# Products for dt with x as the moving operand, 512 columns at once, and transposes back to tokens

## The diff under test

x becomes the moving operand of the products: for each half of the tokens, 4 x 3 matmuls of 512 columns put heads on partitions in a bank `tr[i]`. ScalarE copies each bank to the new tensor `dtT`, and 8 transposes by the identity write it with tokens on partitions to the banks `dtp`, where VectorE reads it as before. The two copies stand ahead of the exponential of `A_log` on ScalarE, and the counts of the semaphore `products` are moved on.

```diff
-        names = ("pre", "mag", ..., "decay", "rest")
+        names = ("pre", "mag", ..., "decay", "rest", "dtT")
-        DT_PRODUCT, SUMS, TURNED = 1, 2, 3
+        DT_PRODUCT, DT_TURNED, SUMS, TURNED = 2, 3, 4, 5
@@ VectorE
-            dve.wait_ge(products, DT_PRODUCT)
+            dve.wait_ge(products, DT_TURNED)
@@ TensorE
             pe.wait_ge(lo_ready, KD + 1)
+            for i in range(2):
+                c = slice(i * SEQ, (i + 1) * SEQ)
+                split3(pe, tr[i][:, :], [((wdt_h[:, k, :], wdt_l[:, k, :]), (K.xh[:, k, c], K.xl[:, k, c])) for k in range(KD)]).then_inc(products, 1)
+            pe.wait_ge(made, 5)
             for t in range(NT):
-                done = split3(pe, dtp[t // 4][:, (t % 4) * H:(t % 4 + 1) * H],
-                              [((K.xh[:, k, t * P:(t + 1) * P], K.xl[:, k, t * P:(t + 1) * P]),
-                                (wdt_h[:, k, :], wdt_l[:, k, :])) for k in range(KD)])
+                pe.wait_ge(hi_ready, KD + 1 + t // 4 + 1)
+                done = pe.transpose(dtp[t // 4][:, (t % 4) * H:(t % 4 + 1) * H], T["dtT"][:, t, :], K.ident[:, :])
             done.then_inc(products, 1)
-
-            pe.wait_ge(made, 5)
@@ ScalarE
                 act.activation(K.xh[:, k, :], x_raw[:, k, :], ACT.Copy).then_inc(hi_ready, 1)
+            for i in range(2):
+                act.wait_ge(products, i + 1)
+                act.activation(half(T["dtT"], i), bank(tr[i]), ACT.Copy).then_inc(hi_ready, 1)
             act.wait_ge(row_full, 48)
```

More of the change, by code:

```diff
@@ L89, in prologue @@
         A = S.sb("A", [P, H])
-        names = ("pre", "mag", "e", "u", "um1", "is1", "lnu", "dt", "am", "Ssum", "Tsum", "expo", "decay", "rest")
+        names = ("pre", "mag", "e", "u", "um1", "is1", "lnu", "dt", "am", "Ssum", "Tsum", "expo", "decay", "rest", "dtT")
         T = {name: S.sb(name, [P, NT, H]) for name in names}
```

## The program it belongs to

```python
x = layernorm(x + ssm(x));  x = layernorm(x + experts(x))
x = layernorm(x + attention(x));  x = layernorm(x + lora(x))
# in ssm:
proj = einsum("bsd,ed->bse", x, in_proj_w)       # its last 128 columns are dt
dt = clip(softplus(proj[..., -128:] + dt_bias), 0, 100)
A_dt = dt * (-exp(A_log))                        # then sums along chunks of 128 tokens,
                                                 # exponentials of them, and the scan itself
```

## The kernel as it stood

| what | before |
|---|---|
| time, median of 3 runs (lowest, highest) | 2976.13 us (2974.08, 2977.84) |
| the profiled execution's own time / its span | 2968.85 us / 2967.0 us |
| TensorE busy over the span | 2809.9 us (95%) |
| VectorE / ScalarE / GpSimd busy | 1833.7 / 1764.8 / 1264.3 us |
| mean granted TensorE clock | 0.983 |
| TensorE busy from 0 to 20 us / 20 to 30 / 40 to 50 | 4.80 / 10.00 / 0.00 us |
| granted clock in each of these three | 1.00 / 1.00 / 1.00 |
| ScalarE, 128x512 from a PSUM bank to SBUF (`gh<-gb` in the scan), mean | 596 ns |
| the 8 transposes `tr<-ident,Ssum` of the prologue, at 65.90 us, together | 1.09 us |
| a 128-column fp32r matmul of attention, start to the start of the next (`a_mo`, at 2389.22 and 2389.34 us) | 0.12 us |
| a weight load of fp32r, in the prologue's products / in attention | 333 ns / 188 ns |

### One profiled run, no edit

The page is one execution under the profiler, slowest core; times in us unless marked ns, Lnnn a source line. Parts: engine busy times, 40 slices in busy tenths (PEclk is TensorE's granted clock), DMA queues, the critical chain, the costliest instruction groups (busy, mean ns, idle before and its releaser), DMA issues. The chain is left out here.

```text
span 2967.0 us, 51120 instructions
## 1 busy us (share of the span) xinstructions
PE 2809.9 (95%) x16712; PEld 2234.2 (75%) x16712; DVE 1833.7 (62%) x3154; ACT 1764.8 (59%) x3137; POOL 1264.3 (43%) x1226
## 2 busy tenths in 40 slices
PE   3599999999999999999999977999999999999997
PEld 3477777777777777777777766888888888888875
DVE  4267767767667667577677655545555555555555
ACT  1387777777777777777877742434444434434433
POOL 0257666667576666666675653111020201111003
PEclk9799999999999999999999988999999999999999
DMA  2322222222221222222222111101010101001001
GB/s 71 109 74 89 74 86 75 74 75 78 90 69 71 74 89 74 89 72 74 82 86 74 58 47 36 36 29 36 21 50 14 50 14 43 29 28 37 20 15 47
DMA packets 65692, 175.20 MB, mean 59 GB/s; under 512 B 15536, under 2 KB 22064, under 8 KB 65456
## 3 DMA queue, kind: packets, MB, share of 16 engines
q1 hardware_dynamic: 65456, 172.32, 16.9%
HBM read 166.98 MB, written 5.31 MB: 58 GB/s over the span
## 5 line engine op out<-in xcount | busy, mean ns | idle before, releaser
L1510 ACT ACTIVATE probs<-a_s,nmax 128x128 f32<-128x128 f32 (+3 forms) x256 | 135.1, 528 | 383.6 <-DVE nmax L1545 383.4
L799 POOL TENSOR_TENSOR M<-srow,cf 128x512 f32<-128x512 f32 x256 | 280.1, 1114 | 102.5 <-DMA srow<-scratch_s_row 102.5
L707 DVE SCALAR_TENSOR_TENSOR hs<-pj,cw,hs 128x511 f32<-128x511 f32 (+2 forms) x384 | 286.0, 745 | 55.7 <-ACT hs L638 46.7
L791 POOL TENSOR_TENSOR yb<-hst,cf 128x512 f32<-128x512 f32 x128 | 142.1, 1110 | 291.1 <-ACT hst L671 269.8
L73 PE MATMUL pj<-xh,whs_h 128*128 128x512 f32 x512 | 213.4, 417 | 43.9 <-POOL whs_l L784 29.7
L73 PE MATMUL pj<-wg_h,xh 128*128 128x512 f32 x512 | 239.9, 469 | 1.4 <-POOL wg_l L784 1.4
L1380 POOL TENSOR_TENSOR awo_l<-araw,awo_h 128x1024 fp32r<-128x1024 f32 x16 | 39.9, 2491 | 468.5 <-ACT awo_h L1376 468.5
L743 DVE TENSOR_TENSOR M<-M,cbm 128x512 f32<-128x512 f32 x256 | 218.1, 852 | 22.4 <-issue 15.0
L73 PE MATMUL ob<-wo_h,gh 128*128 128x512 f32 x512 | 212.8, 416 | 17.6 <-DVE wo_l L715 8.7
L683 ACT ACTIVATE gh<-gb 128x512 fp32r<-128x512 f32 x128 | 76.3, 596 | 220.9 <-PE gb L602 220.8
L1551 DVE TENSOR_TENSOR pT_l<-a_t,pT_h 128x128 fp32r<-128x128 f32 (+3 forms) x256 | 124.3, 486 | 131.3 <-ACT pT_h L1517 131.3
(11 more groups left out here) (270 smaller groups left out, 8378.6 us busy)
## 6 DMA issues: line engine op xcount, KB each, us to landing
srow<-scratch_s_row SPq DMA_DIRECT2D x128, 512.0 KB, 4.8
raw<-in_scan_pieces SPq DMA_DIRECT2D x96, 512.0 KB, 3.3
araw<-in_attention_pieces SPq DMA_DIRECT2D x64, 512.0 KB, 3.2
raw<-in_bc_pieces SPq DMA_DIRECT2D x16, 256.0 KB, 2.6
scratch_coef<-coef SPq DMA_DIRECT2D x1, 2624.0 KB, 9.0
cf<-scratch_coef SPq DMA_DIRECT2D x16, 164.0 KB, 3.9
x_raw<-in_xT SPq DMA_DIRECT2D x1, 2048.0 KB, 8.1
acc<-in_x SPq DMA_DIRECT2D x1, 2048.0 KB, 14.0
```

What stands on the lines that cost most here:

```text
L707: dve.scalar_tensor_tensor(out[:, shift:], bank[:, 0:SEQ - shift], w[:, 3 - shift:4 - shift], out[:, shift:], ALU.mult, ALU.add).then_inc( ...
L791: pool.tensor_tensor(yb[i % 4][:, :, :], hst[i % 2][:, :, :], coef(half, SKIP, 0), ALU.mult).then_inc(skip_ready, 1)
L799: pool.tensor_tensor(M[n % 4][:, :, :], srow[i % 2][:, 4 * a:4 * a + 4, :], cf[half][:, at:at + 4].unsqueeze(2).broadcast_to([P, 4, P]), A ...
L1510: act.activation(probs[i % NZ][:, :], sb_[i % 2][:, 0:width], ACT.Exp, bias=nmax[:, i:i + 1], accum_out=rsum[:, i:i + 1]).then_inc(s_read[ ...
```

## Expected

The prediction took the prologue as serial, with the dt products on its path: 20.6 us shrink to about 8.6 (7.1 products plus 1.5 added), moving the end 12.0 us to about 2964. It forecast 2964.5 us, range 2960.5 to 2968.5.

## Measured

About level: a run takes 0.28% less time than it did.

| what | before | after |
|---|---|---|
| time, median of 10 runs each (lowest, highest) | 2975.78 us (2973.05, 2977.84) | 2967.84 us (2963.81, 2972.25) |
| ratio of the runs, 95% interval | | 0.9972 [0.9963, 0.9981] |
| the profiled execution's own time / its span | 2968.85 / 2967.0 us | 2969.07 / 2967.3 us |
| VectorE's first step on the products (`pre`) | 36.06 us | 24.48 us |
| the scan's first product | 96.67 us | 85.33 us |

The kernel is faster by 0.28%, 7.9 us by the medians. The spans of the two profiles don't show it: the profiled execution of before took 2968.85 us, 4 us less than the fastest of its ten timed runs. So the profiles are compared stretch by stretch, and the gain is taken from the times.

The account below looks back on a forecast made before the run.

Parts of the forecast that it names:

- its sign: Whole kernel: faster by over 0.2%, chance 0.91; within 0.2%, 0.08; slower by over 0.2%, 0.01.
- a clock that doesn't rise during the wide products: Prologue case: 24 wide matmuls at 0.42 us take up to 10.1 us; gain 9 us, end at 2967 us.
- the 96 narrow products take 20.6 us, at the pace of the half clock: Prologue before: 96 matmuls of 128 columns start 0.21 us apart, 20.6 us in all, at half clock.
- the wide products take 7.1 us, with a rise of the clock after 8 of them: Prologue after: first 8 matmuls of 512 columns take 3.4 us, the other 16 take 3.7 us.
- the second copy, four transposes and hand-overs add 1.5 us: Behind the last product: copy 0.6 us, transposes about 0.6, two hand-overs and a drain 0.3; 1.5 us added.
- 12.0 were forecast: Prologue: the step before VectorE's first step shrinks from 20.6 to about 8.6 us, moving the end by 12.0 us.
- what the products save reaches the end almost whole: From prologue to end: a serial chain follows and the rest is the same, so the end moves by 12.0 us.
- The rival, that the clock stays at the half level longer in the scan and gives 11.4 us back: Scan's first tens of microseconds: some 60 matmuls cost 0.19 us more each; 2975.5 us, no change; within 0.2% had chance 0.08.

## Review

### Why the prediction was right in its sign and about the prologue, and forecast half as much gain again as was measured

It forecast 2964.5 us, between 2960.5 and 2968.5, a gain of 11 to 12 us; measured were 2967.84 us and 7.9 us. The time lies in the range, near its upper end, and in part by luck: that end stood for a clock that doesn't rise during the wide products (2967 us). The clock did rise, and the missing microseconds were lost somewhere else.

**The main cause.** The products for dt stood alone on the prologue's serial path, and each narrow matmul cost 0.21 us. With 24 matmuls of 512 columns instead of 96 of 128, the way from the first product to VectorE's first step shrank from 20.86 us (15.20 to 36.06) to 9.42 us (15.06 to 24.48). The changed kernel with its matmuls cut to 128 columns, all else kept, started that step at 37.72 us: the width carries the gain. At the half clock alone, 24 wide ones 0.43 us apart would have taken 10.3 us (an estimate); they took 7.8 us, as the clock rose under them. Raising the clock beforehand is another way to most of it: with idle wide matmuls ahead of the narrow ones, that first step came at 26.21 us. Of the 11.6 us saved ahead of that step, 3.8 were lost again in attention's loop, as shown below, which leaves about the 7.9 us measured.

**That the 96 narrow products take 20.6 us, at the pace of the half clock (1.2 GHz of 2.4): right.** The granted clock is recorded as 1.00 from 20 to 30 us in the kernel before, yet its weight loads take 333 ns where attention's take 188. With 32 idle wide matmuls ahead, the same narrow products took 10.7 us. The Trainium skill, TensorE: Matmul & The Clock Gate, in Part 1, calls the throttled state the default, from which activity releases the engine; the trace agrees for wide matmuls, but narrow ones, back to back for 20.7 us, did not release it.

**That the wide products take 7.1 us, with a rise of the clock after 8 of them: 7.8 us.** The clock rose after eleven, 4.8 us in, and after 5.7 us in a second profile of the same kernel. With the clock raised beforehand they took 5.6 us.

**That the second copy, four transposes and hand-overs add 1.5 us: 1.6 us.** The prologue thus gained 11.4 us where 12.0 were forecast, and 0.1 us more by an earlier start.

**That what the products save reaches the end almost whole, as the rest of the kernel is the same: this step failed.** The computation is the same, but not where it stands in ScalarE's program. The change puts two copies, and their waits, on ScalarE ahead of attention's loop, and in that loop ScalarE then stops a second time per pass without a releaser, 3.5 us in six passes. The loop, between the same two copies of it, took 703.3 us against 699.5. Two such copies put alone into the kernel before, at a time when ScalarE idles, brought the same stall (3.4 us), the same loop (702.9 us) and 3.8 us, 0.14% with an interval of 0.05 to 0.23%. The change with its copies on VectorE instead lost the stall, and took 2962.37 us against 2974.5 for the kernel before in the same runs. 11.6 less 3.8 is 7.8 us, and 7.9 are measured; the interval of that gain is 5.7 to 11.0 us, so an agreement within 0.1 us is chance, while 11.6 us alone lies just outside.

What makes ScalarE stop is not shown outright, but the traces point at the loading of its instructions. Timeline of ScalarE where a pass of the loop begins, first in the changed kernel, then in the one before; under each, the instruction queue's row in the DMA view of 2042 to 2043 us, and of 2050 to 2051 us (packets, MB, share of 16 engines):

```profile
2042.21 1.06 ACT L1380 ACTIVATE wq_h<-araw 128x1024 fp32r<-128x1024 f32 x1 [2.34 <-issue]
2044.25 0.49 ACT L1521 ACTIVATE pT_h<-a_t 128x384 fp32r<-128x384 f32 x1 [0.64 <-issue]
q14 instruction: 1, 0.01, 3.1%
```

```profile
2050.05 1.06 ACT L1376 ACTIVATE wq_h<-araw 128x1024 fp32r<-128x1024 f32 x1 [2.06 <-issue]
2051.35 0.48 ACT L1517 ACTIVATE pT_h<-a_t 128x384 fp32r<-128x384 f32 x1
q14 instruction: 1, 0.01, 3.0%
```

In both kernels one 8 KB packet of queue q14 runs while ScalarE stands idle ahead of `wq_h`, and the next starts 0.4 to 0.7 us after that instruction does. In the kernel before, ScalarE works on past it. In the changed one it stops, and goes on 1.0 to 1.1 us after that packet has ended, in each of the six passes. With two copies put into the kernel before it does the same. The Trainium skill, Runtime: NRT & Kernel Launch, in "Instruction fetch mechanics", says that a taken branch to a page which isn't held waits for that page to be fetched. The trace agrees as far as it goes: the stall of up to 2.3 us stands at the loop's start once per pass, with a packet in it, in every kernel. That the two copies move the `pT_h` instruction behind an edge of a fetched block is the likely reading of the second stall; no record shows where such an edge lies, nor for which engine a packet is.

**The rival, that the clock stays at the half level longer in the scan and gives 11.4 us back: it didn't happen.** The scan's first 14 matmuls ran at the half clock, against seven before, for 1.5 us; two pieces of the scan on, the gain stood at 11.05 us again.

**Why the two spans are alike.** The profile of before was a lucky execution: 2968.85 us, where the ten timed ones took 2973.05 to 2977.84. Of the 11.3 us that the change was ahead at the scan's first product, 3.2 were gone again at attention's first `wq_h`, 3.8 in the loop, and 4.3 from the last `wq_h` to the end. In a second profile of the changed kernel the first and the last of these were 0.6 and 2.9 us, and the loop's was 3.1. These are the windows view's rows of before, then of after (window, its length, busy time and count of PE, PEld, DVE, ACT, POOL, the granted clock, DMA share, GB/s):

```profile
1700.00:1750.00 50.00, 39.32 (x282) 29.60 (x280) 30.71 (x43) 27.80 (x45) 32.17 (x43) 1.00 0.03 11
2900.00:2925.00 25.00, 18.10 (x74) 13.76 (x72) 8.91 (x19) 2.73 (x6) 0.87 (x6) 0.93 0.14 48
```

```profile
1700.00:1750.00 50.00, 38.20 (x230) 27.91 (x228) 26.01 (x38) 20.06 (x33) 26.04 (x50) 0.91 0.01 2
2900.00:2925.00 25.00, 20.23 (x67) 15.55 (x68) 6.50 (x11) 1.19 (x2) 0.54 (x6) 0.73 0.14 46
```

The two kernels are not at the same work at the same time, as the one before is 8 us behind in the first stretch and 4 us in the second. Shifted by that, to 1708 to 1758 us and 2904 to 2929 us, the windows of before read a granted clock of 0.97 and 0.93, still above 0.91 and 0.73. A second profile of the changed kernel read 0.91 and 0.83 in the two stretches. How far such dips hang on where the earlier work ended was not tried.

### What to carry to other kernels

Where products stand alone on a serial path, count what TensorE does per column and read its clock from matmul starts and weight-load durations: widening the moving operand, or keeping TensorE busy with wide matmuls while it waits for data, took the products from 20.7 us to 7.8 and to 10.7 us. Put the helper instructions of such a change on an engine whose later loop doesn't feel them; the same change with its two copies on VectorE took 2962.37 us where 2967.84 and 2966.5 us were measured with them on ScalarE, on other chips. The intervals of their gains overlap, so what separates them is the loop: 699.2 us against 703.3 and 702.6. After a change ahead of a loop, compare the length of one untouched loop between two of its own instructions before crediting or blaming anything else.

### What the runs showed of the hardware that was not expected

- 96 back-to-back pairs of weight load and 128-column fp32r matmul, started at the half clock, stayed there for 20.7 us; started at full clock, the same 96 stayed there for 10.7 us.
- A pair of fp32r weight load and 128-column matmul takes 0.11 us at full clock and 0.21 at the half, start to start. The Trainium skill, TensorE: Matmul & The Clock Gate, "LDWEIGHTS (loading the stationary operand)", gives the time of a load in ns as its columns divided by 1.2, by which 128 columns would take 107 ns, an estimate. The pace at full clock is near it, that at the half clock is twice that. The loads' own records are longer, 188 and 333 ns, and no run shows whether the loads alone set the pace.
- Two instructions more on ScalarE, each with a wait, 2 ms ahead of a loop, made each of its passes about 0.6 us longer.
- The recorded granted clock read 1.00 from 20 to 30 us in the kernel before, where TensorE's instructions were those of the half clock: matmuls 0.21 us apart, weight loads of 333 ns.
- A queue of instruction packets shows up in the DMA view, and ScalarE's stalls without a releaser end 1.0 to 1.4 us after one of its packets has ended: 48 ahead of `wq_h` and 30 ahead of `pT_h`, in eight profiles.
